# A transformer layer's token phase: 21 pipelined steps of one tile in place of steps of two tiles, with the residual row added by a product with the identity

## The edit

The token phase becomes a pipeline of 21 steps, unrolled, each in a loop of one turn (so that the batch number is a register). In step s every engine handles single tiles of different ages. `x + bo` is multiplied by the identity on TensorE into the same PSUM tile as the output projection, so the residual sum is made there. The butterflies move to GpSimd, norms 2 and 3 are applied by ScalarE, and norm 1 by two VectorE passes that read PSUM. ScalarE scales and rounds for the quantisation; the clamps are gone. The diff, cut to its core:

```diff
-TPG = 2
-NPAIR = L // P // TPG
-CHAINS = 2 * NPAIR + 1
-D_FIRST, D_BOTH, D_LAST = 28, 42, 19
-D_BATCH = D_FIRST + (NPAIR - 1) * D_BOTH + D_LAST
+NT = L // P
+LN1, LN2, LN3 = range(3)
+AGE = {LN1: 1, LN2: 2, LN3: 5}
+STEPS = NT + AGE[LN3]
+NST = 3
...
-def pair_steps(eng, step):
-
-
-    step(0, 0, True, False)
-    step(1, 1, True, True)
-    with eng.Fori(0, (NPAIR - 2) // 2) as i:
-        for par in range(2):
-            step(i * 2 + (2 + par), par, True, True)
-    step(NPAIR, 0, False, True)
+def step_of(eng, b):
+
+    return eng.Fori(b, b + 1)
+
+
+def norms_of(s):
+
+    return [k for k in (LN1, LN2, LN3) if 0 <= s - AGE[k] < NT]
...
+        tXB = [rows[:, t, :] for t in range(2)]
+        tXG = [rows[:, 2 + t, :] for t in range(3)]
+        tY = [rows[:, 5 + t, :] for t in range(4)]
+        tB = rows[:, 9, :]
+        tH = [rows[:, 10 + t, :] for t in range(2)]
+        tHT = [rows[:, 12 + t, :] for t in range(2)]
+        tO = [rows[:, r, :] for r in (17, 18, 19)]
+        tQ = rows[:, 20, :]
+        tQB = [rows[:, 21, :].bitcast(BF16)[:, t * D:(t + 1) * D] for t in range(2)]
+        tQT = [rows[:, 22, :].bitcast(BF16)[:, t * D:(t + 1) * D] for t in range(2)]
...
+        ps_wo = [ps_s[:, t, :] for t in range(3)]
+        ps_ht, ps_qt, ps_h = ps_o[:, :], ps_z[:, :], ps_m[:, 0, :]
+        ps_f = [ps_m[:, 1 + t, :] for t in range(2)]
...
+                for s in range(-1, STEPS):
+                    with step_of(sp, b) as bb:
+                        if 0 <= s + 1 < NT - 2:
+                            wait_alone(sp, c_xg, bb * NT + (s + 2), passed)
+                            load_rows(bb, s + 3)
+                            wait_alone(sp, c_wo, bb * NT + (s + 2), passed)
+                            load_context(bb, s + 3)
+                        if 0 <= s - AGE[LN3] < NT:
+                            store(bb, s - AGE[LN3])
+                batch_done(sp, c_st, b, passed)
...
+                for s in range(-1, STEPS):
+                    with step_of(pe, b) as bb:
+                        t = s + 1
+                        if t < NT:
+                            pe.wait_ge(c_ldc[t % 2], bb * (NT // 2 * 16) + (t // 2 + 1) * 16)
+                            if t >= 3:
+                                pe.wait_ge(c_y, bb * NT + (t - 2))
+                            for h in range(NG):
+                                nc.tensor.matmul(ps_wo[t % 3], tC[t % 2][:, h * P:(h + 1) * P], wo_sb[:, h, :],
+                                                 start=h == 0, stop=False)
+                            pe.wait_ge(c_xb, bb * NT + (t + 1))
+                            nc.tensor.matmul(ps_wo[t % 3], ident[:], tXB[t % 2], start=False, stop=True).then_inc(c_wo, 1)
+                        t = s - 3
+                        if 0 <= t < NT:
+                            pe.wait_ge(c_q, bb * NT + (t + 1))
+                            if t >= 1:
+                                pe.wait_ge(c_qtc, bb * NT + t)
                             for c in range(IC):
-                                mm = nc.tensor.transpose(ps_t[t][:, c * P:(c + 1) * P], w[t][:, c * P:(c + 1) * P], ident[:])
+                                mm = nc.tensor.transpose(ps_qt.bitcast(BF16)[:, c * P:(c + 1) * P],
+                                                         tQB[t % 2][:, c * P:(c + 1) * P], identb[:])
+                            mm.then_inc(c_qt, 1)
+                            pe.wait_ge(c_qtc, bb * NT + (t + 1))
+                            if t >= 2:
+                                pe.wait_ge(c_fo, bb * NT + (t - 1))
+                            for c in range(IC):
+                                mm = nc.tensor.matmul(ps_f[t % 2], tQT[t % 2][:, c * P:(c + 1) * P], ternT[:, c, :],
+                                                      start=c == 0, stop=c == IC - 1)
+                            mm.then_inc(c_ffn, 1)
+                        t = s - 2
+                        if 0 <= t < NT:
+                            pe.wait_ge(c_w, bb * NT + (t + 1))
+                            if t >= 1:
+                                pe.wait_ge(c_wtc, bb * NT + t)
+                            for c in range(IC):
+                                mm = nc.tensor.transpose(ps_ht[:, c * P:(c + 1) * P], tH[t % 2][:, c * P:(c + 1) * P], ident[:])
                             mm.then_inc(c_wt, 1)
-                            pe.wait_ge(c_wtc, (g - 1) * TPG + t + 1)
+                            pe.wait_ge(c_wtc, bb * NT + (t + 1))
+                            if t >= 1:
+                                pe.wait_ge(c_q1, bb * NT + t)
                             for c in range(IC):
-                                mm = nc.tensor.matmul(ps_h[t][:, c * P:(c + 1) * P], a[t][:, c * P:(c + 1) * P], hadm[:],
+                                mm = nc.tensor.matmul(ps_h[:, c * P:(c + 1) * P], tHT[t % 2][:, c * P:(c + 1) * P], hadm[:],
                                                       start=True, stop=True)
                             mm.then_inc(c_h, 1)
...
+                for s in range(STEPS):
+                    with step_of(act, b) as bb:
+                        norms = norms_of(s)
+                        if norms:
+                            cols = slice(norms[0], norms[-1] + 1)
+                            act.wait_ge(c_mv, bb * (3 * NT) + moments_by(s))
+                            nc.scalar.activation(lnv[:, s % 2, cols, 0], mv[:, cols, 1], ACT.Sqrt, bias=eps[:]).then_inc(c_sd, 1)
+                        t = s - AGE[LN2]
+                        if 0 <= t < NT:
+                            act.wait_ge(c_rs, bb * (STEPS - 1) + s)
+                            nc.scalar.activation(tY[t % 4], tY[t % 4], ACT.Identity, scale=lnv[:, s % 2, LN2, 1:2],
+                                                 bias=lnv[:, s % 2, LN2, 4:5]).then_inc(c_x1, 1)
+                        t = s - 3
+                        if 0 <= t < NT:
+                            act.wait_ge(c_sc, bb * NT + (t + 1))
+                            nc.scalar.activation(tQ, ps_h, ACT.Identity, scale=qsc[:, t % 2, 2:3], bias=magic[:]).then_inc(c_q1, 1)
+                            if t >= 2:
+                                act.wait_ge(c_qt, bb * NT + (t - 1))
+                            act.wait_ge(c_q1, bb * NT + (t + 1))
+                            nc.scalar.activation(tQB[t % 2], tQ, ACT.Copy, bias=-MAGIC).then_inc(c_q, 1)
+                            if t >= 2:
+                                act.wait_ge(c_ffn, bb * NT + (t - 1))
+                            act.wait_ge(c_qt, bb * NT + (t + 1))
+                            nc.scalar.activation(tQT[t % 2], ps_qt.bitcast(BF16)[:, 0:D], ACT.Copy).then_inc(c_qtc, 1)
+                        t = s - AGE[LN3]
+                        if 0 <= t < NT:
+                            act.wait_ge(c_rs, bb * (STEPS - 1) + s)
+                            nc.scalar.activation(tO[t % NST], tO[t % NST], ACT.Identity, scale=lnv[:, s % 2, LN3, 1:2],
+                                                 bias=lnv[:, s % 2, LN3, 4:5]).then_inc(c_o, 1)
+                        t = s - 2
+                        if 0 <= t < NT:
+                            if t >= 2:
+                                act.wait_ge(c_h, bb * NT + (t - 1))
+                            act.wait_ge(c_wt, bb * NT + (t + 1))
+                            nc.scalar.activation(tHT[t % 2], ps_ht, ACT.Copy).then_inc(c_wtc, 1)
...
+                marks = [0]
+                total = 5 * (STEPS - 1) + 4 * NT
+
+                for s in range(STEPS):
+                    with step_of(dve, b) as bb:
+                        def mark(ins):
+
+                            marks[0] += 1
+                            ins.then_inc(c_dve, 1)
+
+                        def own():
+                            dve.wait_ge(c_dve, bb * total + marks[0])
+
+                        norms = norms_of(s)
+                        if norms:
+                            cols = slice(norms[0], norms[-1] + 1)
+                            mean, var = mv[:, cols, 0], mv[:, cols, 1]
+                            sd, r, a, w, nb = (lnv[:, s % 2, cols, k] for k in range(5))
+                            if 0 <= s - 2 - AGE[LN2] < NT:
+                                dve.wait_ge(c_x1, bb * NT + (s - 1 - AGE[LN2]))
+                            if 0 <= s - 2 - AGE[LN3] < NT:
+                                dve.wait_ge(c_o, bb * NT + (s - 1 - AGE[LN3]))
+                            dve.wait_ge(c_sd, bb * (STEPS - 1) + s)
+                            mark(nc.vector.reciprocal(r, sd))
+                            own()
+                            mark(nc.vector.tensor_tensor(a, r, r, ALU.mult))
+                            own()
+                            mark(nc.vector.scalar_tensor_tensor(out=w, in0=var, scalar=LN_EPS, in1=a, op0=ALU.add, op1=ALU.mult))
+                            own()
+                            mark(nc.vector.tensor_scalar(w, w, -0.5, 1.5, ALU.mult, ALU.add))
+                            own()
```

(156 more changed lines are left out.)

165 lines of the change are left out of this document (14 added, 151 removed).

## What the kernel has to compute

```python
attn = softmax(q @ k.T * scale + bias)          # three key columns masked
ctx = attn @ v                                  # per head, then joined
y = x + (ctx @ Wo.T + bo)
h = layernorm(y) * gamma + beta                 # norm 1, eps 1e-5
x1 = layernorm(x + h)                           # norm 2
xh = x1 @ H                                     # 512 x 512 Hadamard matrix
scale = clip(max(abs(xh), axis=-1), 1e-5) / 7
xq = clip(round(xh / scale), -8, 7) * scale
out = layernorm(x1 + xq @ ternary(weight).T)    # norm 3; weights are -1, 0, 1 times a row scale
```

## Baseline

| | |
|---|---|
| time, median of 3 runs | 5915.57 us (5913.42 to 5923.06) |
| profiled execution, its own time | 5918.79 us |
| span of its trace | 5916.7 us |
| busy: TensorE / VectorE / ScalarE / GpSimd | 86% / 65% / 41% / 52% |
| granted TensorE clock, 5300 to 5640 us (attention) | 1.00 of full |
| granted TensorE clock, 5640 to 5914 us (token phase) | 0.69 of full |

### Its profile

The page is one execution under the profiler, slowest core; times in us unless marked ns, Lnnn a source line. Parts: engine busy times, 40 slices in busy tenths (PEclk is TensorE's granted clock), DMA queues, the critical chain, the costliest instruction groups (busy, mean ns, idle before and its releaser), DMA issues.

```text
span 5916.7 us, 89211 instructions
## 1 busy us (share of the span) xinstructions
PE 5113.6 (86%) x25133; PEld 2540.5 (43%) x25161; DVE 3822.4 (65%) x6400; ACT 2444.1 (41%) x4698; POOL 3058.0 (52%) x909
## 2 busy tenths in 40 slices
PE   6999999985599999997569999999657999999954
PEld 3444444433344444443334544444334444444422
DVE  4666565658575757575856665657684757575768
ACT  0445454531154545453125454545213545454511
POOL 1555565652165656564226565656323756565622
PEclk8999999987799999998789999999778999999976
DMA  5323223221313141412121323232213141413121
GB/s 120 71 59 72 59 61 67 52 60 50 73 36 86 33 86 33 86 33 67 54 65 36 84 47 72 49 74 46 61 46 78 33 86 33 86 33 86 33 72 43
DMA packets 255591, 358.52 MB, mean 61 GB/s; under 512 B 17009, under 2 KB 104849, under 8 KB 255122
## 3 DMA queue, kind: packets, MB, share of 16 engines
q1 hardware_dynamic: 255122, 352.81, 26.3%
HBM read 212.67 MB, written 33.55 MB: 42 GB/s over the span
## 4 chain that ended last, share of the span: by engine, by line
PE 72%; DVE 11%; DMA 10%; issue 3%; ACT 3%; SPq 1%; POOL 0%; ACTq 0%; DVEq 0%; POOLq 0%
PE ps_m L436 20%; PE ps_s L451 17%; PE ps_o L476 15%; DMA qst<-lo 6%; PE ps_z L456 4%; PE ps_m L422 4%; PE ps_m L403 3%; PE ps_m L411 3%; DMA xk<-in_xT_dram 3%; PE ps_s L501 2%; DVE stats L742 2%; PE ps_m L515 1%; SPq L257 1%; PE ps_s L515 1%; ACT prob L604 1%
## 5 line engine op out<-in xcount | busy, mean ns | idle before, releaser
L706 DVE TENSOR_REDUCE umax<-ps_m 128x1 f32<-128x512 f32 x4160 | 2565.3, 683 | 715.5 <-PE ps_m L436 715.5
L604 ACT ACTIVATE prob<-ps_s 128x512 f32<-128x512 f32 x4096 | 2125.0, 601 | 1650.1 <-PE ps_s L451 1429.2
L900 POOL TENSOR_TENSOR acc<-acc,prob 128x2048 f32<-128x2048 f32 x512 | 2345.9, 4582 | 454.3 <-ACT prob L604 430.5
L451 PE MATMUL ps_s<-qst,kst 99*128 99x512 f32 x4096 | 1694.4, 429 | 129.0 <-ACT prob L604 76.4
L436 PE MATMUL ps_m<-kst,qst 97*128 97x512 f32 x4160 | 1726.4, 423 | 30.6 <-DMA qst<-lo 30.6
L451 PEld LDWEIGHTS ps_s<-qst,kst 99*128 99x128 f32 x4096 | 759.3, 189 | 1206.6 <-ACT prob L604 660.4
L476 PE MATMUL ps_o<-prob,vst 128*32 128x512 f32 x8192 | 1092.0, 605 | 0.0
L436 PEld LDWEIGHTS ps_m<-kst,qst 97*128 97x128 f32 x4160 | 793.3, 191 | 471.5 <-DVE umax L706 331.7
L900 POOL TENSOR_TENSOR acc<-prob 128x2048 f32<-128x2048 f32 x64 | 293.0, 4578 | 741.0 <-ACT prob L604 741.0
L686 DVE SCALAR_TENSOR_TENSOR lo<-ps_m,bias,hi 128x512 fp32r<-128x512 f32 x134 | 100.6, 751 | 777.6 <-ACT hi L583 456.0
L884 POOL TENSOR_TENSOR obuf<-obuf,zinv 128x512 f32<-128x512 f32 x64 | 82.1, 1283 | 911.7 <-DVE zinv L719 911.7
(11 more groups left out here) (106 smaller groups left out, 2534.9 us busy)
## 6 DMA issues: line engine op xcount, KB each, us to landing
xk<-in_xT_dram SPq DMA_DIRECT2D x70, 1024.0 KB, 8.8
xq<-in_xT_dram SPq DMA_DIRECT2D x67, 1024.0 KB, 8.8
kst<-hi SPq DMA_DIRECT2D x136, 256.0 KB, 10.3
qst<-hi SPq DMA_DIRECT2D x132, 256.0 KB, 5.6
kst<-lo SPq DMA_DIRECT2D x68, 256.0 KB, 10.0
wq<-in_wT_dram SPq DMA_DIRECT2D x67, 256.0 KB, 9.4
qst<-lo SPq DMA_DIRECT2D x66, 256.0 KB, 6.8
ctxT_dram<-obuf SPq DMA_DIRECT2D x64, 256.0 KB, 2.6
```

The source lines that it names most:

```text
L451: nc.tensor.matmul(ps_s[:, (i * HG * NKC + HG * c + h) % NSB, :], kst[i // NQB % 2][0:RALL, h, c * P:(c + 1) * P], qst[i % 2][0:RALL, h, : ...
L604: nc.scalar.activation(prob[:, c % NPB, h, :], ps_s[:, (i * HG * NKC + HG * c + h) % NSB, :], ACT.Exp, scale=SCALE).then_inc(ex, 1)
L706: nc.vector.tensor_reduce(umax[:, m, kb:kb + 1], ps_m[:, u % NMB, :], AX.X, ALU.max).then_inc(mred, 1)
L900: nc.gpsimd.tensor_tensor(acc[:], a, prob[:, c % NPB], ALU.add).then_inc(padd, 1)
```

## Expected

TensorE was to bind each full step at about 11.6 us; a batch sums to 215 us against 274 us, saving 236 us in all, about 200 us kept: 5,715 us, between 5,640 and 5,800.

## Timing with the edit

Run time went down by 6.2%.

The changed kernel takes 5553.43 us (median of 4 runs, 5545.01 to 5560.26), against 5917.08 us for the kernel before on the same chip: a ratio of 0.9384, 95% interval 0.9368 to 0.9400. That is 364 us faster, 91 us a batch; the forecast was 200 us, and the range ended at 5,640 us. The span of the trace is 5549.7 us.

The account below looks back on a forecast made before the run.

Parts of the forecast that it names:

- a full step: Token phase, steady stretch: a TensorE step of about 11.6 us, summed from rows of the old token phase.
- loads and first projection: Start of each batch's token phase: 16 us.
- filling steps: Token phase, three steps a batch that fill the pipeline: 20 us.
- twelve full steps: Token phase, steady stretch of each batch: 139 us.
- draining: Token phase, six steps a batch that empty the pipeline: 37 us.
- last store: End of each batch's token phase: 3 us.
- the bare sum: Token phase, 215 us a batch against 274 us: 59 us saved a batch, 236 us in all.
- The deduction for what no row priced: Of 236 us saved, about 200 us kept, for register arithmetic and one-turn loops around each step.
- The feared slow end: Handoffs between five engines or code fetch stretch 21 steps to 13.5 us: about 6,030 us; chance of slower 0.06.
- "TensorE binds": Token phase step: TensorE sets it at about 11.6 us, VectorE needing near 10 us with gaps.

## Afterwards

### Why the prediction was wrong

The direction was right, and so was the picture: a full step lasts as long as the chain through TensorE, and VectorE no longer sets it. The size was off; 200 us were forecast and 364 us measured.

**The step that failed: TensorE's durations were read at a clock that the change does away with.** The forecast summed a full step from rows of the old token phase: projection 5.5 us, transposes 1.1 us, Hadamard product 2.1 us, quantised product 1.0 us with its transposes 0.5 us, and waits of 1.4 us: 11.6 us. There the granted clock was 0.72 on average, a mix of its two levels, and TensorE sat idle for nearly half of each pair; when that idle time was filled with products that nobody reads, the old kernel's clock came to 0.97. In the new order it rests at most 0.8 us at a time, the clock is 1.00, and the same instructions take 4.3, 0.6, 1.16, 1.03 and 0.4 us. With waits of 1.5 us, and a few tenths of overlap between them, the step is 8.66 us. The Trainium skill ("TensorE: Matmul & The Clock Gate", section "What's actually happening") names two states of the clock gate, half and full rate, half rate being the default. The trace agrees: 2.07 and 1.16 us for one and the same Hadamard product, with the longer times in the stretches where TensorE rested.

**That one term is the whole net miss within a batch.** The forecast for a batch was 215 us: loads and first projection 16, filling steps 20, twelve full steps 139, draining 37, last store 3. Twelve steps at 8.66 us are 104 us, 35 us less, and 215 - 35 = 180 us; measured were 179.9 us. That the sum closes so well is in part luck: loads with the first projection took 15.6 us, as forecast, but the filling steps took 15.2 us, 5 us less than forecast, and drain and store 45.2 us, 5 us more, with the clock down to 0.65 in the draining steps. Over four batches 35 us make 140 us: the 236 us of the bare sum become 376 us, and 364 us were measured.

**The deduction for what no row priced was not needed.** Some 36 us were held back for register arithmetic and for the one-turn loops around each step. In the steady stretch TensorE's only idle time is behind ScalarE's two copies, so loops and code of the 21 unrolled steps cost that chain nothing that shows. With the 140 us the 36 us make 176 us, 12 us more than the miss of 164 us. The feared slow end, 13.5 us a step for handing a tile through five engines, did not come.

**The main cause of the gain is that VectorE, which set the pace before, works half as long for a tile, in an order in which the engines no longer take turns.** Before, VectorE was busy for 13.3 us a tile and the tile took 15.45 us; now it is busy for 6.5 us and the step, 8.66 us, follows the chain through TensorE. With butterflies, residual addition and two normalisations put back on VectorE, but the pipeline of single tiles kept, the kernel took 5632.27 us: four fifths of the gain stay, at a step of 10.2 us of which VectorE works 9.4 us. Of the 5.2 us a tile that this kernel saves, 3.9 us are VectorE's shorter work and 1.3 us its shorter waits and gaps. By the traces the butterflies account for 1.6 us of the 3.9 us (3.3 us a tile before, where two of the four ran, in whole or in part, beside GpSimd's work, and 1.7 us here), and the quantising passes, now on ScalarE, for 1.2 us. Norm 1 in two passes brings VectorE nothing: 1.5 us, where one pass and an addition took 1.4 us. No run has the new order with all of the old work, or the old order with less of it, so how much the order alone is worth stays open.

**The pieces, each alone.** With the butterflies alone put back on VectorE the kernel took 5636.12 us, about 89 us of the gain lost. With all four pieces put back it lost 77 us, no more: there the butterflies didn't meet GpSimd's additions and took 1.7 us a tile, and not up to 3.75 us. So a good part of the 89 us is the price of that meeting and not of the butterflies themselves. With the product with the identity alone replaced by an addition on VectorE it took 5557.15 us against 5553.43 us: that part of the change is neither gain nor loss. It adds 0.86 us to TensorE's step, but without it TensorE waits for the quantised tile instead, and the step is only 0.2 us shorter. "TensorE binds" was therefore too simple: the projection runs beside a leg over VectorE and ScalarE that is nearly as long.

**The clock is part of the gain only together with the new order.** When idle products, whose result nobody reads, held TensorE's clock at 0.97 in the old kernel, a pair of tiles fell from 30.9 to 28.8 us and the kernel by 0.57% (0.39% to 0.75%), about 34 us, or some 55 us by an estimate without the delay that the idle products cause in the first pair of a batch; VectorE still set the pace. When idle products kept TensorE at work in the drain of the new kernel, a draining step fell from 9.9 to 7.9 us, with more work in it, and the kernel to 5530.95 us; its interval still touches that of the kernel without them (0.9340 to 0.9371 of the old time, against 0.9368 to 0.9400). No run measured what the clock alone is worth in a full step of the new order; the forecast's own sum at the old mix of clocks, 11.6 us against 8.66 us, is an estimate of it.

### What to carry to other kernels

When a change takes TensorE from half idle to nearly always busy, do not price its work by rows of the old stretch: read the granted clock beside each row, and find the same instruction at the other level, or one of its size in a stage whose clock is 1.00. Here one pair of the old trace held both: a projection of 4.72 us, and one of 3.60 us right behind other products. Then name the leg that runs beside each piece of a pipelined step before counting on what a piece costs or saves: 0.86 us taken out of TensorE's step here gave 0.2 us. A stage that drains or waits can become slower per step than the full one, so look there too.

### What the hardware showed that was not expected

- A VectorE addition of two operands in SBUF (128x256) took 0.42 us alone and 1.4 to 1.5 us when GpSimd ran an addition of 1.3 us beside it, and ended 0.3 us behind that GpSimd instruction. In the kernel with four pieces back on VectorE, where the two did not meet, all four stayed at 0.42 us. The Trainium skill ("GPSIMD Engine Reference", section "1. Specifications") says that GpSimd's SBUF interfaces are shared with VectorE and that VectorE instructions with two SBUF inputs contend with it; the trace agrees, and shows the size here. Passes of the new kernel with one operand in PSUM kept their 0.67 to 0.75 us beside GpSimd's work.
- Idle products (products whose result nobody reads) made a kernel faster: 16 in each of four draining steps, 3.62 us of TensorE's time a step, shortened those steps by 2 us. In the old kernel 36 of them followed by a rest of 2.9 us left the Hadamard product at 2.07 us; 50, with hardly any rest behind them, and 3 more behind each tile's transposes brought it to 1.16 us.
